# Products of zeros on TensorE ahead of the first projection

**Trace summary.** One profiled execution on the slowest core, in us unless ns is written; L12 is line 12 of the kernel. 1 busy time (PEld: TensorE's weight loads), 2 busy tenths in 40 slices (PEclk: granted clock), 3 DMA queues, 4 the chain that ended last, 5 costly groups with the idle time before them and its releaser, 6 DMA issues.

```text
span 423.6 us, 7589 instructions
## 1 busy us (share of the span) xinstructions
PE 366.6 (87%) x2615; PEld 302.3 (71%) x2633; DVE 274.6 (65%) x579; ACT 193.9 (46%) x549; POOL 162.3 (38%) x138
## 2 busy tenths in 40 slices
PE   4879889898999999899999989999949999666664
PEld 2767678697788899787899878897724666544444
DVE  3399788879977767986775995776864334213215
ACT  2557866344765544757725467641103333111210
POOL 2447844344853405756244587220034221000002
PEclk9699999999999999999999998999999999898989
DMA  7990001000000010000001006996958999999952
GB/s 250 388 290 2 2 2 51 0 2 1 3 31 2 2 50 0 0 31 0 0 0 50 2 0 220 326 300 213 272 152 303 274 263 261 249 251 270 268 118 99
DMA packets 19602, 52.90 MB, mean 125 GB/s; under 512 B 2580, under 2 KB 9332, under 8 KB 19576
## 3 DMA queue, kind: packets, MB, share of 16 engines
q1 hardware_dynamic: 18536, 49.61, 40.1%
q0 software_dynamic: 768, 2.62, 2.1%
q10 hardware_dynamic: 272, 0.33, 0.3%
HBM read 50.18 MB, written 2.38 MB: 124 GB/s over the span
## 4 chain that ended last, share of the span: by engine, by line
PE 44%; DVE 20%; DMA 13%; issue 9%; SPq 6%; ACT 5%; POOL 2%; DVEq 0%; POOLq 0%; ACTq 0%
PE bank L1370 8%; PE bank L1300 7%; DMA rotation<-in_w_down_b 6%; PE bank L1355 6%; PE bank L1569 4%; PE bank L1328 3%; PE bank L1610 3%; DVE nmax L847 3%; SPq L382 3%; ACT area L587 3%; DMA mod_s<-mod_d 2%; SPq L377 2%; PE bank L1621 2%; DMA rows_d<-row_s 2%; PE bank L1344 2%
## 5 line engine op out<-in xcount | busy, mean ns | idle before, releaser
L469 POOL TENSOR_TENSOR rotation<-rotation 128x512 f32<-128x512 f32 x40 | 57.0, 1426 | 63.1 <-ACT rotation L555 62.8
L1300 PE MATMUL bank<-h_cur,weights 128*128 128x256 f32 x480 | 69.3, 299 | 4.3 <-DVE mixing L863 2.2
L1300 PEld LDWEIGHTS bank<-h_cur,weights 128*128 128x128 f32 x480 | 63.3, 201 | 9.6 <-DVE mixing L863 4.0
L587 ACT ACTIVATE area<-bank,nmax 128x128 f32<-128x128 f32 (+1 forms) x128 | 52.3, 422 | 33.0 <-DVE nmax L847 32.9
L481 POOL TENSOR_TENSOR area<-area,rinv 128x512 f32<-128x512 f32 x32 | 36.7, 1167 | 45.2 <-DVE rinv L853 45.2
L1370 PE MATMUL bank<-weights,split_s 128*128 128x256 f32 x384 | 50.3, 286 | 1.5 <-DVE split_s L875 1.3
L1370 PEld LDWEIGHTS bank<-weights,split_s 128*128 128x128 f32 x384 | 47.3, 191 | 3.5 <-issue 2.8
L554 ACT ACTIVATE rotation<-bank 64x512 f32<-64x512 f32 x40 | 23.8, 595 | 38.4 <-DVE area L834 38.0
L1197 DVE SCALAR_TENSOR_TENSOR area<-area,bank 128x176 f32<-128x176 f32 x16 | 5.4, 337 | 51.4 <-ACT area L713 51.4
L1355 PE MATMUL bank<-mixing 128*128 128x512 f32 x144 | 37.3, 403 | 0.3 <-DVE mixing L869 0.3
L1569 PE MATMUL bank<-split_s 128*128 128x256 f32 x256 | 37.6, 305 | 0.0
(11 more groups left out here) (152 smaller groups left out, 622.0 us busy)
## 6 DMA issues: line engine op xcount, KB each, us to landing
slots<-in_w_gate SPq DMA_DIRECT2D x11, 704.0 KB, 13.9
slots<-in_w_up SPq DMA_DIRECT2D x11, 704.0 KB, 16.9
slots<-in_w_down_a SPq DMA_DIRECT2D x11, 384.0 KB, 17.4
slots<-in_w_down_b SPq DMA_DIRECT2D x11, 320.0 KB, 20.9
rotation<-in_w_gate SPq DMA_DIRECT2D x3, 704.0 KB, 13.8
rotation<-in_w_up SPq DMA_DIRECT2D x3, 704.0 KB, 18.1
slots<-in_wq SPq DMA_DIRECT2D x4, 512.0 KB, 9.9
slots<-in_wo SPq DMA_DIRECT2D x4, 512.0 KB, 10.5
```

What stands on the lines that cost most here:

```text
L469: nc.gpsimd.tensor_tensor(swap_s[:, r % 2], swap_s[:, r % 2], sin.unsqueeze(1).to_broadcast([P, 2, SEQ]), ALU.mult).then_inc(sin_done, 1)
L587: last = nc.scalar.activation(dst[:, g % 2, h, :], scores[:, n * w:(n + 1) * w], ACT.Exp, bias=nmax[:, g % 2, col:col + 1], accum_out=psum ...
L1300: last = mm(dst[:, i * SEQ:(i + 1) * SEQ], by_feature(k)[:, u, c, h * HD:(h + 1) * HD], h_cur[:, v, c, :], start=(c == u == v == 0), stop= ...
```

**Old kernel.**

| what | value |
|---|---|
| time, median of 3 runs (lowest, highest) | 424.53 us (422.06, 434.68) |
| profiled execution: its own time, its span | 425.43 us, 423.6 us |
| mean granted clock of TensorE over the span | 0.970 |
| busy: TensorE products, weight loads, VectorE, ScalarE, GpSimd | 87%, 71%, 65%, 46%, 38% |
| chain that ended last, by engine | TensorE 44%, VectorE 20%, DMA 13% |
| zeros in `zero_s` ready (memset L446 begins at 0.82 us, takes 0.53) | 1.35 us |
| first product of TensorE (waits for a DMA of the modulation weights) | 5.99 us |

**Task.**

```python
mod = (_silu(L0_c) @ L0_wmod).reshape(L0_c.shape[0], 6, 1, -1)
sa, ca, ga, sb, cb, gb = (mod[:, 0], mod[:, 1], mod[:, 2], mod[:, 3], mod[:, 4], mod[:, 5])
...
h = _layernorm(x, axis=-1) * (1 + ca) + sa
x = x + ga * _L0_attn_ref(h, L0_attn_wq, L0_attn_wk, L0_attn_wv, L0_attn_wo)
h = _layernorm(x, axis=-1) * (1 + cb) + sb
x = x + gb * _L0_ffn_ref(h, ...)
# inside _L0_attn_ref
q = (x @ wq).reshape(B, S, N_HEADS, hd)
k = (x @ wk).reshape(B, S, N_KV_HEADS, hd)
q = _apply_rope(q, angles)
k = _apply_rope(k, angles)
```

**Patch.** TensorE multiplies a tile of zeros (128x128 stationary, 128x512 moving, bf16) into a PSUM bank whose contents the next user overwrites: nine times before it waits for the modulation weights, six times after the small modulation products, and four times after the transposes. The result isn't read.

```diff
+            def keep_clock(n):
+
+                for _ in range(n):
+                    mm(work[1][:], zero_s[:, 0:P], zero_s[:], start=True, stop=True, skip_group_check=True)
+
+            pe.wait_ge(sentinels, 4)
+            keep_clock(9)
 
             pe.wait_ge(in_mod_t, 16)
             pe.wait_ge(silu_c, 1)
...
             last.then_inc(mod_row0, 1)
             modulation_t(0)
+            keep_clock(6)
             pe.wait_ge(in_ident, 16)
             first_rows(0)
+            keep_clock(4)
```

**Forecast.** It took TensorE, at half clock around the first projection, to be on the path that sets the end. Sum: 424.5 - 2.4 (projection at full clock) + 0.5 (later transposes) = 422.6 us, range 420.6 to 425.2.

**After the run.** Run time went down by 1.2%.

The changed kernel took 421.74 us (median of 20 executions, 413.93 to 430.76) against 424.97 us for the kernel before (20 executions, 419.17 to 439.55): 3.2 us less by the medians. The ratio is 0.9882, with a 95% interval of 0.9834 to 0.993, that is 5.0 us less; it leaves out the executions that lie over 1.5% above the fastest of their kernel, as the medians don't. The forecast was 1.9 us less.

The account below looks back on a forecast made before the run.

Parts of the forecast that it names:

- free: Before the modulation weights: nine products of zeros, 2.1 us or at most 4.1, fit in the wait until 5.99 us.
- its account of the clock: Around the first projection: the granted clock falls at about 12.4 us and is 0.50 in 14 to 16 us.
- The zeros hold the clock through the first projection: First projection: zeros keep full clock, so 24 products take 3.11 us instead of 5.49; chance 2 in 3.
- Those 2.4 us should be passed on: After the first projection: its 2.4 us saving goes on over VectorE, ScalarE and GpSimd to the rotation of the keys.
- some tenths: Downstream of the projection: VectorE, nearly full from 23 us, may swallow some tenths of the gain.
- The six begin the transposes 0.5 us later, on the path: Before the transposes: six zeros take 1.4 us from 10.24 us, but transposes could begin at 11.14; costs 0.5 us.
- The four are free: After the transposes: four products of zeros take 0.9 us inside a wait of 1.48 us, at no cost.
- the gain named in the sum: First projection: 2.4 us less from running its 24 products at full clock.

**Why the prediction was wrong.**

**The main cause, which the prediction priced at nothing, is the nine products of zeros ahead of the modulation weights.** It called them free, since they lie in a wait, and gave them no gain either: its account of the clock begins with the fall at 12.4 us, as if the four modulation products behind the nine ran at full clock already, and the granted clock does read 1.00 there. They don't: at the start of an execution TensorE is at its half level (1.2 GHz), which that column doesn't show. The four products took 3.38 to 3.78 us in all five traces of kernels without the nine. In five traces with the nine they took 1.98, 2.10, 2.54, 2.59 and, once, 3.78 us. The first event that the traces record of the clock is its rise to full: at 8.7 us or later in the five traces without the nine, at 4.2 to 7.1 us in four with them and at 10.1 us in the one that took 3.78 us. So the nine raise the clock in time in most executions, and give up to 1.5 us on the path to the first projection. By the Trainium skill ("TensorE: Matmul & The Clock Gate", Part 1, "What's actually happening") the throttled state is the default and activity releases it, and the moment varies from run to run, since the monitor isn't tied to the kernel's start; the durations here agree, with 0.45 us for each of the nine zeros (4.02 / 9) against 0.22 us for each of the six (1.31 / 6, by the chain of the changed kernel).

What shows it are kernels with only some of the zeros. To make a gain of a few us visible, most of the expert weights were left unloaded in all kernels of that comparison. The kernel without zeros then took 403.16 us (median of 6), the nine alone 398.43 us, the whole change 399.92 us, and the six and four alone 402.00 us. With the nine the mean is 3.4 us lower than without them (12 executions each, standard error 1.0); with the six and four it is 0.4 us lower than without them (1.2). With the nine alone, the first projection ran at half clock just as before (5.49 us), and still the fifth query or key projection, the point by which the start can be compared, began at 26.84 us, against 27.95 to 29.68 us in five traces without the nine; in four traces of kernels with all the zeros it began at 26.48, 26.65, 26.90 and, where the clock rose late, 28.48 us. From there to 246 us all ten traces take the same 218.2 to 218.3 us, so the gain is carried.

**"The zeros hold the clock through the first projection": right.** With the six and four the first 24 products took 3.12 to 3.14 us in every trace, against 5.49 us where the clock fell ahead of them, and 5.31 us in the one trace in which it hadn't risen yet.

**"Those 2.4 us should be passed on": wrong, and the step that carried the forecast.** The six and four alone reach the fifth projection at 28.10 and 28.28 us, no earlier than kernels without zeros at 27.95 and 28.18 us. From the end of the first 24 products to the fifth projection 11.3 us pass with the six and four, and 9.4 to 9.5 us in the three traces with that projection at half clock: 1.9 of the 2.4 us are lost on the way. They are lost between VectorE and GpSimd. The rotary embedding behind the projection now begins beside other work of VectorE: GpSimd's first product with sines takes 2.30 us instead of 1.27, VectorE waits for it, and VectorE's sum behind it takes 1.75 us beside GpSimd's second product instead of 0.68. VectorE's next step begins at 21.51 us, against 21.40 us in the kernel before. By the Trainium skill ("Trainium Architecture — The Big Picture", "What this means for kernel authors") these two engines share a port pair under an exclusive lock; the durations agree with that, though no run here took one engine away. Two other suspects are ruled out: a weight chunk that lands at 14.3 us and holds up ScalarE, and a fall of the clock near 24 us that makes the values' products take 4.5 us instead of 3.0. From the end of the first 24 products to VectorE's first sum it takes 3.0 us with the late split and without, and from there to the fifth projection 8.3 us with the fall of the clock and without. The prediction allowed "some tenths" for all this.

**"The six begin the transposes 0.5 us later, on the path": about right.** From the eight small products to the transposes it takes 2.1 to 2.4 us with the six and 1.8 us without them, that is 0.3 to 0.5 us more, and the first projection begins 0.2 to 0.5 us later by the same measure. "The four are free" was right: they end 0.6 us before the first projection begins.

**The size.** The forecast was 1.9 us less; the medians differ by 3.2 us and the ratio says 5.0 us. That the median of the changed kernel came near the forecast time is luck: the gain named in the sum isn't there, and one that isn't in the sum took its place. Over all executions of the full kernels the mean is 422.1 us (26 of the changed one) against 426.3 us (60 of the kernel before), 4.2 us less with a standard error of 1.1. The comparison of executions puts 3.4 us (1.0) of such a gain on the nine. The traces explain less: the fifth projection begins at 27.1 us in the mean of five traces with the nine and at 28.4 us in the mean of five without, 1.4 us earlier. The end of the attention part comes at 298.7 and 301.0 us in the full changed kernel instead of 301.4 and 301.6, that is 0.4 to 2.9 us earlier. In the 298.7 us trace 1.4 us of this stem from a fall of the clock near 254 us that didn't come. That fall was absent in three traces of kernels with all the zeros, but also in one without any, and present in the other six, the nine alone among them (from 253 to 257 us); so it isn't shown to hang on the zeros. A second such place is the load of the last sequence's modulation rows near 290 us, for which VectorE waited 2.4 to 9.0 us in all five traces without the nine and in only two of five with them; whether the zeros matter to it isn't shown either. The rest of the 4.2 us, some 3 us with an error of 1, stays open: it may lie in these two places, in the stage of the experts or in the error, as that stage took 115.5 and 122.0 us in two traces of the very same kernel before.

**What to carry to other kernels.**

At the start of a kernel, price each product of TensorE by its own duration in the trace and compare it with the same form later on; don't trust a clock column before its first change. If the first real product waits for a transfer anyway, try products of zeros in that wait: here they cost nothing, and in four of five traces they brought the products behind them to full clock sooner. Further on, ask first which engine the next step waits for, and what that engine will run beside once it starts earlier: a projection made 2.4 us shorter gave at most 0.3 us, because the rotation behind it was paced by two other engines that slowed each other.

**What the runs showed of the hardware that wasn't expected.**

- The granted clock read 1.00 from the first microsecond in all traces, while 24 products took 5.31 us from 13.96 us on, the half-clock time. The first event recorded of the clock in that trace is a rise at 18.9 us; the half level ahead of it leaves no mark in that column.
- The same kernel starts in different ways: in three traces without zeros the clock rose during the modulation products twice and near the end of the first projection once, and the fifth projection began at 27.95, 28.18 and 29.68 us.
- Part of the difference between traces comes from transfers. The load of the last sequence's modulation rows is queued with the first expert weights; it took 10.33 us in the trace of the kernel before and 16.98 us in that of the kernel without zeros and with few expert weights, so that VectorE waited 2.6 and 9.0 us for it, and it stands in the chain of both, the kernel before first:

```profile
280.52 10.33 DMA mod_s<-mod_d
```

```profile
280.52 16.98 DMA mod_s<-mod_d
```
